# Gate-weight transfers on ScalarE's queue, three identity products and new first and last lists

## The diff under test

SyncE no longer has a piece for the gate weights: ScalarE issues the same two transfers as the first two instructions of its program. `busy_clock` runs three products and not four. GpSimd, ScalarE, VectorE and TensorE each have an `opening` that goes three graphs further, written out piece by piece, and a `closing` in another order; SyncE's opening goes three loads further. No piece is added or dropped otherwise, and the order inside `step` stays.

```diff
-WARM = 4
+WARM = 3
...
-            @once
-            def load_gates():
-                load_weights([(gate0[0][:, :, 0:F], c(w0t[F:2 * F, :], FC), gate0_in),
-                              (gate0[0][:, :, F:2 * F], c(w0t[0:F, :], FC), gate0_in)])
...
-            opening = ((load, 0), (load_gates, 0), (load, 1), (load_hops, 0), (load, 2), (load_scores, 0),
...
+            opening = ((load, 0), (load, 1), (load_hops, 0), (load, 2), (load_scores, 0), (load_w2, 0),
+                (load_rows, 0), (load, 3), (load_bias, 0), (load_v, 0), (load_w1, 0), (load_qk, 0), (load, 4),
+                (load_mask, 0), (load, 5), (load, 6), (load, 7), (load, 8), (load, 9))
...
-            run_steps(step, G, opening, 7, 2, closing)
+            run_steps(step, G, opening, 10, 2, closing)
...
         @block.scalar
         def _(act):
+            for half in (1, 0):
+                act.dma_start(gate0[0][:, :, (1 - half) * F:(2 - half) * F],
+                              w0t[half * F:(half + 1) * F, :].rearrange("(c p) n -> p c n", c=FC))\
+                    .then_inc(gate0_in, 16)
+
...
-            opening = ((adj_hi_copy, 0), (edge_columns, 0), (hi_gates, 0), (norm0, 0), (adj_hi_copy, 1),
-                (l0_copies, 0), (edge_scale, 0), (gb_copy, 0), (s_hi_copy, 0), (norm0, 1), (agg_scale, 0),
...
+            opening = ((edge_columns, 0), (adj_hi_copy, 0), (hi_gates, 0), (norm0, 0), (edge_scale, 0),
+                (l0_copies, 0), (hi_k10, 0), (s_hi_copy, 0), (gb_copy, 0), (norm0, 1), (agg_scale, 0),
...
-                (stats0, 1), (h0_lo, 0), (degree, 2), (mean0, 1), (incidence, 1), (edge_clamp, 1),
-                (incidence, 2), (degree_inv, 0), (edge_clamp, 2), (degree_inv, 1), (gb_lo_part, 0),
-                (degree_clamp, 2), (stats0, 2), (s_sum, 0), (fill_scores, 0), (node_clamp, 0), (node_rec, 0),
-                (mean0, 2), (edge_inv, 1), (stats1, 0), (mean1, 0), (edge_hi_part, 1), (h0_lo, 1), (degree, 3),
-                (edge_inv, 2), (degree_clamp, 3), (edge_hi_part, 2), (sum_bias, 0), (lo_k2u, 0), (h1_lo, 0),
...
+            opening = ((incidence, 0), (degree, 0), (edge_clamp, 0), (edge_inv, 0), (stats0, 0), (mean0, 0),
+                (degree_clamp, 0), (edge_hi_part, 0), (lo_gates, 0), (degree, 1), (incidence, 1), (stats0, 1),
+                (h0_lo, 0), (mean0, 1), (degree, 2), (edge_clamp, 1), (degree_clamp, 1), (degree_inv, 0),
+                (edge_inv, 1), (gb_lo_part, 0), (degree_inv, 1), (degree_clamp, 2), (degree_inv, 2),
+                (fill_scores, 0), (s_sum, 0), (edge_hi_part, 1), (node_clamp, 0), (stats0, 2), (node_rec, 0),
+                (incidence, 2), (edge_clamp, 2), (stats1, 0), (mean1, 0), (edge_inv, 2), (mean0, 2),
+                (h0_lo, 1), (edge_hi_part, 2), (lo_k2u, 0), (sum_bias, 0), (h1_lo, 0), (lo_k10, 0),
...
-            run_steps(step, G, opening, 6, 1, closing)
+            run_steps(step, G, opening, 9, 0, closing)
...
-                (h1_transposes, 0), (l0_gates, 1), (l1_product2, 0), (l1_spread, 0), (l0_incidence, 1),
-                (l0_aggregate, 1), (l1_products10, 0), (l1_transpose, 0), (l1_hop1, 0), (l0_transposes, 2),
+                (h1_transposes, 0), (l0_gates, 1), (l1_product2, 0), (l0_aggregate, 1), (l1_spread, 0),
+                (l0_incidence, 1), (l1_products10, 0), (l0_transposes, 2), (l1_transpose, 0), (l1_hop1, 0),
...
-                (l0_aggregate, -2), (l0_incidence, -2), (h3_transposes, -7), (l1_products10, -3),
-                (l1_transpose, -3), (l2_out, -6), (l1_hop1, -3), (l0_transposes, -1), (l3_products, -7),
+                (h3_transposes, -7), (l0_incidence, -2), (l0_aggregate, -2), (l1_products10, -3),
+                (l1_transpose, -3), (l2_out, -6), (l0_transposes, -1), (l1_hop1, -3), (l3_products, -7),
...
-            run_steps(step, G, opening, 4, -1, closing)
+            run_steps(step, G, opening, 7, -1, closing)
```

More of the change, by code:

```diff
@@ L456, in base_sum @@
                     .then_inc(base_done, 1)
[L458 to L476, removed]
@@ new lines, in _ @@
+            opening = ((adj_lo_part, 0), (rstd0, 0), (degree_scale, 0), (edge_lo_part, 0), (shift0, 0),
+                (rstd0, 1), (degree_scale, 1), (shift0, 1), (x1_sum, 0), (rstd0, 2), (rstd1, 0), (shift1, 0),
+                (degree_scale, 2), (adj_lo_part, 1), (edge_lo_part, 1), (edge_lo_part, 2), (shift0, 2),
+                (x1_sum, 1), (rstd0, 3), (x1_bias, 0), (rstd1, 1), (x1_bias, 1), (shift1, 1),
+                (degree_scale, 3), (adj_lo_part, 2), (x2_sum, 0), (shift0, 3), (x1_sum, 2), (rstd2, 0),
+                (rstd0, 4), (shift2, 0), (rstd1, 2), (shift1, 2), (base_x, 0), (x2_sum, 1), (base_beta, 0),
+                (edge_lo_part, 3), (base_h2, 0), (adj_lo_part, 3), (base_sum, 0), (x1_bias, 2),
+                (degree_scale, 4), (shift0, 4), (base_x, 1), (x1_sum, 3), (edge_lo_part, 4), (rstd2, 1),
+                (rstd0, 5), (shift2, 1), (rstd1, 3), (shift1, 3), (base_h2, 1), (rstd4, 0), (x2_sum, 2),
+                (degree_scale, 5), (shift0, 5), (adj_lo_part, 4), (hidden_scale, 0), (base_beta, 1),
+                (base_sum, 1), (rstd2, 2), (base_beta, 2), (shift2, 2), (x1_sum, 4), (rstd1, 4),
+                (adj_lo_part, 5), (x1_bias, 3), (shift1, 4), (rstd4, 1), (edge_lo_part, 5), (base_x, 2),
+                (x2_sum, 3), (hidden_scale, 1), (rstd0, 6), (degree_scale, 6), (rstd3, 0), (shift3, 0),
+                (shift0, 6), (base_x, 3), (x1_bias, 4), (base_h2, 2), (x1_sum, 5), (rstd2, 3), (base_sum, 2),
+                (shift2, 3), (rstd1, 5), (rstd0, 7), (h3m_lo_part, 0), (shift1, 5), (edge_lo_part, 6),
+                (x2_sum, 4), (rstd4, 2), (rstd3, 1))
@@ new lines, in _ @@
+            closing = ((adj_lo_part, -2), (shift3, -7), (hidden_scale, -6), (x1_bias, -3), (base_h2, -5),
+                (base_beta, -5), (rstd2, -4), (degree_scale, -1), (edge_lo_part, -1), (shift0, -1),
+                (x1_sum, -2), (base_sum, -5), (rstd1, -2), (shift1, -2), (shift2, -4), (h3m_lo_part, -7),
+                (x2_sum, -3), (rstd4, -5), (base_beta, -4), (base_x, -4), (rstd2, -3), (shift2, -3),
+                (hidden_scale, -5), (base_h2, -4), (rstd3, -6), (shift3, -6), (base_sum, -4),
+                (adj_lo_part, -1), (x1_bias, -2), (base_x, -3), (x1_sum, -1), (rstd4, -4), (hidden_scale, -4),
+                (base_beta, -3), (rstd1, -1), (shift1, -1), (x2_sum, -2), (base_x, -2), (h3m_lo_part, -6),
+                (rstd3, -5), (rstd2, -2), (shift2, -2), (x1_bias, -1), (shift3, -5), (base_h2, -3),
+                (rstd4, -3), (base_h2, -2), (hidden_scale, -3), (rstd3, -4), (h3m_lo_part, -5), (x2_sum, -1),
+                (shift3, -4), (rstd2, -1), (shift2, -1), (base_beta, -2), (rstd4, -2), (base_sum, -3),
+                (hidden_scale, -2), (h3m_lo_part, -4), (base_x, -1), (rstd3, -3), (base_h2, -1), (shift3, -3),
+                (base_sum, -2), (rstd4, -1), (hidden_scale, -1), (h3m_lo_part, -3), (base_beta, -1),
+                (base_sum, -1), (rstd3, -2), (shift3, -2), (h3m_lo_part, -2), (rstd3, -1), (shift3, -1),
+                (h3m_lo_part, -1))
@@ L484, in step @@
                         piece(g)
-            run_steps(step, G, opening, 5, 0, closing)
+            run_steps(step, G, opening, 8, 0, closing)
         @block.scalar
         def _(act):
+            for half in (1, 0):
+                act.dma_start(gate0[0][:, :, (1 - half) * F:(2 - half) * F],
+                              w0t[half * F:(half + 1) * F, :].rearrange("(c p) n -> p c n", c=FC))\
+                    .then_inc(gate0_in, 16)
             def hi(name):
@@ L663, in _ @@
[L663 to L669, removed]
-                (norm3, -5), (sh_hi_copy, -2), (softmax, -6), (scores, -1), (h3_mask, -5), (transition, -1),
[L671 to L676, removed]
@@ new lines, in _ @@
+            opening = ((edge_columns, 0), (adj_hi_copy, 0), (hi_gates, 0), (norm0, 0), (edge_scale, 0),
+                (l0_copies, 0), (hi_k10, 0), (s_hi_copy, 0), (gb_copy, 0), (norm0, 1), (agg_scale, 0),
+                (l0_copies, 1), (adj_hi_copy, 1), (hi_k2u, 0), (norm1, 0), (adj_hi_copy, 2), (edge_scale, 1),
+                (h1_hi, 0), (norm0, 2), (gb_copy, 1), (g2s_copy, 0), (hi_w1, 0), (scores, 0), (s_hi_copy, 1),
+                (agg_scale, 1), (transition, 0), (trans_copy, 0), (edge_scale, 2), (l0_copies, 2),
+                (q1_copy, 0), (norm1, 1), (norm0, 3), (h1_hi, 1), (gb_copy, 2), (s_hi_copy, 2), (g2s_copy, 1),
+                (hi_w2, 0), (scores, 1), (agg_scale, 2), (transition, 1), (trans_copy, 1), (l0_copies, 3),
+                (norm2, 0), (q1_copy, 1), (norm1, 2), (sh_hi_copy, 0), (h1_hi, 2), (hi_mv, 0),
+                (adj_hi_copy, 3), (edge_scale, 3), (g2s_copy, 2), (gb_copy, 3), (scores, 2), (agg_scale, 3),
+                (s_hi_copy, 3), (transition, 2), (norm0, 4), (trans_copy, 2), (hidden_relu, 0), (q1_copy, 2),
+                (norm2, 1), (l0_copies, 4), (norm1, 3), (sh_hi_copy, 1), (h1_hi, 3), (edge_scale, 4),
```

(120 more changed lines are left out.)

49 lines of the change are left out of this document (removed).

## The program it belongs to

```
h = relu(layernorm(x)); x = x + relu([h, adj@h / deg] @ W0.T)                        # L0
h = relu(layernorm(x)); T = rownorm(adj * exp(leaky(sj + si + ab)))
                        x = x + relu(h@Wk0 + T@h@Wk1 + T@T@h@Wk2 + sum(bk))          # L1
h = relu(layernorm(x)); S = D^-1 H B^-1 H^T, H = (adj != 0)
                        r = layernorm(relu(S@h@W1.T + b1))*gamma + beta
                        x = x + S@r@W2.T + b2 + h                                    # L2
h = relu(layernorm(x)); q, k = split(h@Wqk); w = mask * sum(q * (adj@(k*mask))) / 16
                        x = x + softmax(w)[:, None] * (h@Wv)                         # L3
```

## The kernel as it stood

| what | us |
|---|---|
| median of 3 runs (1539.43 to 1541.16) | 1540.11 |
| the profiled execution | 1536.87 |
| its span | 1535.1 |
| TensorE busy in the span | 1509.8 |
| VectorE, GpSimd, ScalarE busy | 1391.9, 1302.6, 1257.9 |
| TensorE idle, 0 to 40 us | 5.63 |
| TensorE idle, 40 to 80 us | 4.13 |
| TensorE idle, 80 to 1500 us | 0.00 |
| TensorE idle, 1500 us to the end of the span (1535.1) | 12.2 |

### One profiled run, no edit

The page is one execution under the profiler, slowest core; times in us unless marked ns, Lnnn a source line. Parts: engine busy times, 40 slices in busy tenths (PEclk is TensorE's granted clock), DMA queues, the critical chain, the costliest instruction groups (busy, mean ns, idle before and its releaser), DMA issues.

```text
span 1535.1 us, 37432 instructions
## 1 busy us (share of the span) xinstructions
PE 1509.8 (98%) x9776; PEld 1340.5 (87%) x9776; DVE 1391.9 (91%) x6035; ACT 1257.9 (82%) x3723; POOL 1302.6 (85%) x2707
## 2 busy tenths in 40 slices
PE   7899999999999999999999999999999999999996
PEld 5788888888888888888888888888888888888885
DVE  5899999999999999999999999999999999999985
ACT  5788888888888888888888888888888888888874
POOL 3888888888888888888888888888888888888884
PEclk9999999999999999999999999999999999999999
DMA  5101111111111111111111111111111111111000
GB/s 151 29 29 40 35 32 37 37 32 33 42 32 32 42 32 33 41 34 32 37 37 32 35 40 32 32 43 32 32 43 32 32 37 37 32 36 39 31 12 21
DMA packets 78752, 57.02 MB, mean 37 GB/s; under 512 B 9168, under 2 KB 78160, under 8 KB 78544
## 3 DMA queue, kind: packets, MB, share of 16 engines
q1 hardware_dynamic: 78544, 54.63, 11.8%
HBM read 37.82 MB, written 16.78 MB: 36 GB/s over the span
## 4 chain that ended last, share of the span: by engine, by line
PE 96%; DVE 1%; SPq 1%; issue 1%; ACT 0%; DMA 0%; POOL 0%; DVEq 0%; ACTq 0%; POOLq 0%
PE bank L1051 88%; PE bank L1197 2%; PE bank L1131 2%; PE bank L1104 2%; PE bank L1215 1%; PE bank L1147 1%; PE bank L1152 1%; SPq L277 0%; DMA bk<-bk 0%; DVE w_lo L696 0%; DVE stats L776 0%; SPq L327 0%; SPq L330 0%; SPq L333 0%; DVE w L750 0%
## 5 line engine op out<-in xcount | busy, mean ns | idle before, releaser
L374 POOL TENSOR_TENSOR rstd<-mean_var,minus_half 128x1 f32<-128x1 f32 x640 | 348.6, 551 | 19.6 <-DVE mean_var L781 19.5
L539 ACT ACTIVATE h<-x,shift,rstd 128x256 f32<-128x256 f32 x384 | 229.6, 599 | 39.7 <-POOL shift L388 33.1
L1051 PE MATMUL bank<-w_hi,h1t_hi 128*128 128x258 f32 (+1 forms) x512 | 184.4, 360 | 1.2 <-DVE h1t_lo L878 1.2
L430 POOL TENSOR_TENSOR x<-hop_max,x1b 128x256 f32<-128x256 f32 x128 | 93.9, 734 | 97.8 <-DVE hop_max L918 97.8
L1051 PE MATMUL bank<-w_lo,h1t_hi 128*128 128x258 f32 (+1 forms) x512 | 174.7, 341 | 0.0
L1051 PE MATMUL bank<-w_hi,h1t_lo 128*128 128x258 f32 (+1 forms) x512 | 173.0, 338 | 0.0
L776 DVE BATCH_NORM_STATS2 stats<-x 128x6 f32<-128x256 f32 x384 | 160.9, 419 | 3.1 <-POOL x L405 2.3
L405 POOL TENSOR_TENSOR x<-agg_relu,x_in 128x256 f32<-128x256 f32 x128 | 94.3, 736 | 80.5 <-ACT agg_relu L574 80.4
L1051 PE MATMUL bank<-w_hi,sz_hi 128*128 128x256 f32 x512 | 153.2, 299 | 1.4 <-DVE sz_lo L934 1.4
L1051 PE MATMUL bank<-w_hi,sz_lo 128*128 128x256 f32 x512 | 143.4, 280 | 0.0
L1051 PE MATMUL bank<-w_lo,sz_hi 128*128 128x256 f32 x512 | 143.0, 279 | 0.0
(11 more groups left out here) (171 smaller groups left out, 6186.7 us busy)
## 6 DMA issues: line engine op xcount, KB each, us to landing
x_in<-x SPq DMA_DIRECT2D x128, 128.0 KB, 2.1
out<-y SPq DMA_DIRECT2D x128, 128.0 KB, 1.9
adj_t<-adj_tr SPq DMA_DIRECT2D x128, 64.0 KB, 1.9
adj_in<-adj SPq DMA_DIRECT2D x128, 64.0 KB, 1.8
w<-wk SPq DMA_DIRECT2D x3, 256.0 KB, 4.0
w<-w0t SPq DMA_DIRECT2D x2, 256.0 KB, 3.0
w_raw<-w2t SPq DMA_DIRECT2D x1, 512.0 KB, 4.1
w<-w1t SPq DMA_DIRECT2D x1, 512.0 KB, 7.2
```

The lines of the kernel that those rows point to most:

```text
L374: pool.tensor_tensor(r, mean_var[n][:, g.s, 1:2], minus_half[:], ALU.pow)\
L430: pool.tensor_tensor(x2[:, g.s, :], hop_max[:, g.s2, :], x1b[:, g.s2, :], ALU.add)\
L539: act.activation(dst, src, ACT.Relu, bias=shift[n][:, g.s:g.s + 1], scale=rstd[n][:, g.s:g.s + 1]).then_inc(done, 1)
L1051: mm = pe.matmul(dst, a, b, start=start and i == 0, stop=stop and i == len(pairs) - 1, skip_group_check=not (start and stop))
```

## Expected

TensorE, without a gap from 200 to 700 us, was taken as the bound, so only the two ends could gain. 1.3 + 1.1 + 0.6 + 0.6 = 3.6 us less gave 1536.5 us, between 1532.5 and 1541.0.

## Measured

Change in run time: +0.26%.

The changed kernel took 1541.8 us (median of 20 runs, 1540.35 to 1544.38), the kernel before 1538.25 us (20 runs, 1535.92 to 1541.16). The ratio is 1.0026, with a 95% interval of 1.0020 to 1.0032: slower by about 4 us.

What follows compares the result with a forecast made beforehand.

Steps and rivals of the forecast that it cites:

- the term for the head: Head, up to the first gate product: 1.6 us less, of which 1.3 us survive to the end.
- The gate weights were to land about 1 us sooner: Head: gate weights issued by ScalarE beside SyncE's loads of graph 0 should land about 1 us sooner.
- The last identity product: Head: a quarter of 6.41 us of identity work, no longer covering the time when h0 is ready.
- The chain of work that ends last: After the head: hangs on bias rows, 5.95 us from issue to landing, now issued two transfers sooner; 1.3 us survive.
- The new lists: Graphs 1 to 6: 1.1 us of the 3.25 us TensorE idle at 40 to 60 us, plus 0.6 us up to 80.
- The end: Last pieces keep their order: 0.6 us of the 3.71 us TensorE idle between 1520 and 1530 us.
- The strongest way to the other side: Head: TensorE's clock falls, transfers delay first adjacency, 4 us lost, lists give nothing: 1544 us; slower by over 0.2%: 0.11.

## Review

### Why the prediction was wrong

The kernel became 0.26% slower where a gain of 3.6 us was forecast. The step that failed is the term for the head, 1.6 us less up to the first gate product, of which 1.3 us were to survive: it counted earlier gate weights and less identity work as gains, and the sum had no term for the delay of graph 0's own data or for TensorE's clock. The first gate product came 1.20 us later instead, at half clock.

The main cause: the early gate transfers made graph 0's data late, one identity product fewer no longer covered the wait, and TensorE's clock fell to 0.50 just as the real products began. In the profile of the changed kernel TensorE is idle for 2.86 us ahead of the first transposes, and the clock is 0.50 from about 10 to 22 us. When the gap was filled with two more identity products, with all else as changed, the ratio to the kernel before fell from 1.0026 to 1.0006 (0.9997 to 1.0015); when instead the gate weights went back behind graph 0's loads, with three products, it also fell to 1.0006 (0.9997 to 1.0014). Either way 0.0020 of the 0.0026 is gone, 3.1 us of 4.0.

The two repairs act on different halves of the cause. With five identity products the data stay late (transposes at 9.57 us), and the mean granted clock of an execution rises from 0.9917 to 0.9939. With the gate weights back, the clock stays as low (0.9920), but the first gate product starts 2.21 us sooner. So late data with the clock held up, or a low clock with early data, cost 0.0006 each, and both together 0.0026. The mean clock does not order everything: with four identity products it is 0.9938, as with five, at a ratio of 1.0016 (1.0007 to 1.0025). Not run was the kernel before with more than four products: one fewer cost it 0.0009 by itself (0.9999 to 1.0018), so some of what the two products gave may be had in any such head.

The gap's length and the loss go together in the changed kernel: 2.86 us of gap with three identity products, 1.0026; 1.43 us with four, 1.0016; 0.64 us with five, 1.0006. Only the first and the last of these are apart by their intervals. In the profile the clock from 10 to 20 us is 0.50, 0.72 and 1.00 in the same order. The Trainium skill says of TensorE's clock, in "TensorE: Matmul & The Clock Gate", section "What's actually happening": "the default state is throttled, and activity releases the throttle." The traces agree: behind the gap of 2.86 us the first product of 512 columns takes 0.76 us, in the kernel before 0.47, and with five identity products 0.47 too.

Point by point:

- The gate weights were to land about 1 us sooner by the new issue. The profiles bear that out roughly: their issue comes 1.4 us earlier (0.72 against 2.10 us), and the median time to landing is 3.6 us instead of 3.0. This is where the forecast failed all the same, because I counted the transfer that was moved and not the one that it now ran beside. Graph 0's adjacency is issued at 1.64 us in both kernels and was used at 5.36 us instead of 3.64, and h0 hangs on it; with only the transfers moved it was late too (5.30 us). The rest of h0's delay is GpSimd's first rstd, 1.0 us longer beside VectorE's split of the gate weights. The high part of the gate weights could start only 0.18 us sooner (5.57 against 5.75 us). The Trainium skill, "DMA: Bandwidth & Descriptors", section "Issuing engines are not separate DMA queues", says that transfers issued by different engines run on the same 16 DMA engines and interleave. The trace agrees with the delay of 1.72 us.
- The last identity product was to be in the way of h0. In the kernel before it was, by at most 0.9 us (h0's norm ended at 7.30 us, the transposes started at 8.19). In the changed kernel h0 came at 9.8 us, and the product that was taken away was the cover for it. Of 1.6 us less up to the first gate product nothing came: it started at 11.56 us, 1.20 us later.
- The chain of work that ends last was to leave the bias rows. It did: VectorE adds them at 21.82 us without a wait. But nothing was gained by that, since the chain now ran through graph 0's late data and the products at half clock.
- The new lists were to give 1.7 us up to 80 us, 1.1 of them from the 3.25 us of idle time from 40 to 60 us. Alone they cost 1.5 us (ratio 1.0010, 1.0002 to 1.0019), and that idle time grew to 3.85 us, in the changed kernel to 5.49. Their first part is good: alone, the transposes of the third graph start at 26.72 us instead of 29.54. Then ScalarE's copy of q1 stands behind a norm that waits for GpSimd, and TensorE waits 2.07 us. With those two pieces exchanged the lists alone came to 0.9999 (0.9990 to 1.0007) and the changed kernel to 1.0019 (1.0009 to 1.0028); both point to this order, but neither pair of intervals is apart.
- The end was to give 0.6 us. It gave nothing that can be seen: the first store is 6.4 us later in the profiles and the span is 6.5 us longer.
- The strongest way to the other side was named rightly, late adjacency and a clock that falls, but it was thought to be much less likely than it was. The sum had no term for the clock, although the kernel before already showed a clock of 0.56 from 14 to 16 us.

What stays open is the rest of 0.0006, which the intervals do not tell from nothing, and why the same two parts cost less under the old lists: there the transfers and the three products together make nearly the same gap (2.79 us) and the same clock of 0.50 from 10 to 20 us, but cost only 1.0013 (1.0003 to 1.0022), no more than the sum of the two alone.

### What to carry to other kernels

When a transfer is issued earlier, ask which transfer now shares the way with it and what hangs on that one; here 512 KB of weights delayed 128 KB of adjacency that the first layer needed sooner. Idle-looking filler on TensorE is a cover for the time until the first data, so it is to be sized against the latest arrival of those data after the change, not before it. In a head where TensorE is still waiting, price each gap twice: once for its length and once for the clock of the products behind it.

### What the runs showed of the hardware

One GpSimd instruction on a single column took 1.56 us instead of 0.56 when it started 0.06 us after VectorE's subtraction over 1024 columns (6.77 us, 1.22 us long), and another one 1.33 us instead of 0.27 beside the same kind of subtraction at 44.34 us. Both ended only after VectorE's instruction had (0.40 us and 0.14 us after it). The Trainium skill describes in "SBUF — State Buffer", section "SBUF: two separate sides", a port pair that VectorE and GpSimd share as an exclusive lock, which a VectorE instruction with two SBUF inputs takes too. The traces agree. With only the gate transfers moved, the same first instruction started 0.22 us ahead of VectorE's subtraction and took 0.56 us, and the next one on GpSimd took 0.97 us instead of 0.20 beside it. No run here took the overlap away altogether.

TensorE's granted clock is not the same in every execution of one kernel. Among 20 runs of the changed kernel its mean over the execution went from 0.989 (1544.38 us) to 0.995 (1540.56 us), a spread as large as the effect that was to be explained; the slower runs are by and large those with the lower clock (correlation -0.83). In the profiled execution, the one trace of them that is kept, the clock is below 1.00 at both ends: 0.79 in the first 40 us and 0.87 in the last 35.1 us. Single profiles of such a kernel can be read for order and waits, not for a difference of 0.2%.
